# 16-head cross-attention: score matmuls from two row halves of the array, a reordered prologue, lasting key and value weight buffers

**Profiler page.** The page is one execution under the profiler, slowest core; times in us unless marked ns, Lnnn a source line. Parts: engine busy times, 40 slices in busy tenths (PEclk is TensorE's granted clock), DMA queues, the critical chain, the costliest instruction groups (busy, mean ns, idle before and its releaser), DMA issues. The chain is left out here.

```text
span 2172.7 us, 27976 instructions
## 1 busy us (share of the span) xinstructions
PE 1739.0 (80%) x9231; PEld 1075.0 (49%) x9235; DVE 1150.3 (53%) x1827; ACT 784.9 (36%) x1235; POOL 686.8 (32%) x481
## 2 busy tenths in 40 slices
PE   3757799999998796787769984996599999548993
PEld 1424444444445574535536662774344444337883
DVE  5685777778885576464433224555533344461103
ACT  4255344444444353583413323554011122541220
POOL 2311747888872200000011105000122344513441
PEclk9578899999999798898579995997699999768997
DMA  3001000000000000303701105004155677885444
GB/s 120 0 1 33 0 1 1 1 1 1 1 1 1 21 2 1 66 1 112 274 25 34 34 20 195 20 2 184 61 181 181 242 287 279 315 305 174 154 148 140
DMA packets 96117, 196.68 MB, mean 91 GB/s; under 512 B 18870, under 2 KB 58128, under 8 KB 95760
## 3 DMA queue, kind: packets, MB, share of 16 engines
q1 hardware_dynamic: 67552, 120.57, 15.1%
q0 software_dynamic: 22320, 74.47, 10.9%
q10 hardware_dynamic: 6144, 0.31, 0.2%
HBM read 131.61 MB, written 63.70 MB: 90 GB/s over the span
## 5 line engine op out<-in xcount | busy, mean ns | idle before, releaser
L2948 DVE COPY yb_l_gu<-y_ps_l_gu 128x1024 f32<-128x1024 f32 x78 | 95.5, 1224 | 191.8 <-PE y_ps_l_gu L2896 191.8
L1358 DVE TENSOR_REDUCE peak_l0nb<-aux_ps_l0nb 128x2 f32<-128x1024 f32 x123 | 149.7, 1217 | 78.1 <-PE aux_ps_l0nb L1128 77.9
L1283 ACT ACTIVATE probs_l0nb<-st_ps_l0nb 128x1024 f32<-128x1024 f32 x128 | 124.5, 1024 | 155.5 <-PE st_ps_l0nb L1156 155.5
L2896 PE MATMUL y_ps_l_gu<-w_up_l3w,xT_l_gu 128*128 x312 | 141.5, 597 | 6.4 <-issue 4.9
L2896 PE MATMUL y_ps_l_gu<-w_gate_l3g,xT_l_gu 128*128 x312 | 142.7, 601 | 0.6 <-ACT xT_l_gu L2919 0.6
L3044 PE MATMUL y_ps_l_down<-w_down_l3n,xT_l_down 128*128 x624 | 142.0, 381 | 0.0
L1169 PE MATMUL out_ps_l0nb<-probs_l0nb,v_l0nb 128*64 128x512 f32 x512 | 135.2, 618 | 0.0
L2562 POOL DMA_INDIRECT xb_l_gu<-xn_scratch,tokengate_l3w x39 | 37.1, 951 | 284.7 <-issue 193.1
L1387 DVE TENSOR_TENSOR total_l0nb<-probs_l0nb 128x1024 f32<-128x1024 f32 x64 | 123.6, 1931 | 4.1 <-ACT probs_l0nb L1283 3.2
L2919 ACT ACTIVATE xT_l_gu<-xT_ps_l_gu 128x256 f32<-128x256 f32 x78 | 29.7, 381 | 260.9 <-PE xT_ps_l_gu L2879 260.7
L3044 PEld LDWEIGHTS y_ps_l_down<-w_down_l3n,xT_l_down 128*128 128x128 f32 x624 | 116.4, 191 | 14.4
(11 more groups left out here) (596 smaller groups left out, 3838.3 us busy)
## 6 DMA issues: line engine op xcount, KB each, us to landing
l_y_gate<-yb_l_gu SPq DMA_DIRECT2D x39, 512.0 KB, 3.2
l_y_up<-yb_l_gu SPq DMA_DIRECT2D x39, 512.0 KB, 5.3
w_l2w<-L_ffn_w_dram SPq DMA_DIRECT2D x16, 1024.0 KB, 11.9
w_gate_l3g<-L_w_gateT_dram SPq DMA_DIRECT2D x8, 1024.0 KB, 14.4
w_up_l3w<-L_w_upT_dram SPq DMA_DIRECT2D x8, 1024.0 KB, 11.7
l_inter<-w_gate_l3g SPq DMA_DIRECT2D x16, 512.0 KB
w_down_l3n<-L_w_downT_dram SPq DMA_DIRECT2D x8, 1024.0 KB, 11.5
rows_l3o<-l_y_down SPq DMA_DIRECT2D x16, 256.0 KB, 5.8
```

The lines of the kernel that those rows point to most:

```text
L1283: nc.scalar.activation(probs[:, p % RING, :, :], st_ps[:, j, :, :], ACT.Exp, scale=DH ** -0.5)\
L1358: nc.vector.tensor_reduce(peak2[:, u % 2, r // 2, r % 2, :], row_banks(number)[0][:, :, :], AX.X, ALU.max).then_inc(aux_empty, 1)
L2896: last = nc.tensor.matmul(y_ps[:, j, n * WIDE:(n + 1) * WIDE], xT[:, j, c * P:(c + 1) * P], w[:, ds(e, 1), c, n * WIDE:(n + 1) * WIDE].rea ...
L2948: nc.vector.tensor_copy(yb[:, at, :], y_ps[:, (q * blocks + r) % 2, 0:DOUT]).then_inc(y_evac, 1)
```

**Old kernel.**

| | us |
|---|---|
| median of 3 runs | 2178.03 (2176.88 to 2178.04) |
| profiled execution, its own time | 2174.98 |
| its span in the trace | 2172.7 |
| TensorE matmul busy over the span | 1739.0 (80%) |
| VectorE busy | 1150.3 (53%) |
| ScalarE busy | 784.9 (36%) |
| GpSimd busy | 686.8 (32%) |
| layer 1: first load of the attention issued | 712.74 |
| layer 3: first load of the attention issued | 1333.73 |

**Task.**

```python
def _L1_xattn_ref(query, key_value, Wq, bq, Wk, bk, Wv, bv, Wo, bo):
    NUM_HEADS = 16
    CLAMP = 10000.0
    ...
    D = Cq // H                       # 16
    scale = D ** (-0.5)
    q = (query @ Wq + bq).reshape(B, Nq, H, D).transpose(0, 2, 1, 3)
    k = (key_value @ Wk + bk).reshape(B, Nkv, H, D).transpose(0, 2, 1, 3)
    v = (key_value @ Wv + bv).reshape(B, Nkv, H, D).transpose(0, 2, 1, 3)
    attn = jnp.einsum('bhqd,bhkd->bhqk', q, k) * scale
    attn = jnp.clip(attn, -CLAMP, CLAMP)
    attn = jax.nn.softmax(attn, axis=-1)
    attn = jnp.where(jnp.any(jnp.isnan(attn)), jnp.asarray(1.0 / Nkv, attn.dtype), attn)
    x = jnp.einsum('bhqk,bhkd->bqhd', attn, v).reshape(B, Nq, Cq)
    return x @ Wo + bo

# layer 3: the same without the clip and the isnan line
x = x + _L1_xattn_ref(_layernorm(x, axis=-1), ctx_768, ...)
...
x = x + _L3_xattn_ref(_layernorm(x, axis=-1), ctx_768, ...)
```

**Patch.** The score matmuls of a group are split by row halves: the product for heads 0 to 3 uses rows 0 to 63 and that for heads 4 to 7 rows 64 to 127, each of 308 columns as before, into the same two banks. A key matrix has 4 heads instead of 8, and `in_half`, the head mask folded over the halves, replaces the mask. TensorE waits for the key matrix of a group (`kbd_set`), for the values (`v_set`) and for `wq` (`wq_in`) by separate marks; the values are computed into another PSUM buffer; three of the four key matrices and the values are built by VectorE between the first groups; the means of layer 1 move to the end. `wkv`, `bqk` and `bv` live in buffers that last from layer 1 on; layer 3's are loaded during the combination that ends layer 2, and all of layer 1's by the sync queue. A few buffers of the routing stages move into `xnT`.

```diff
+def load_heads(nc, engine, S, A, layer):
+    h = S.heads
+    w_in, b_in = S.heads_in[layer]
+    engine.dma_start(h.wkv[:, 0, :, :], A[layer + "_Wk"]...).then_inc(w_in, 16)
+    engine.dma_start(h.wkv[:, 1, :, :], A[layer + "_Wv"]...).then_inc(w_in, 16)
+    with nc.allow_non_contiguous_dma(reason="biases, one per partition"):
+        engine.dma_start(h.bqk[:, 0, :], A[layer + "_bq"]...).then_inc(b_in, 16)
+        engine.dma_start(h.bqk[:, 1, :], A[layer + "_bk"]...).then_inc(b_in, 16)
+    engine.dma_start(h.bv[:, :], A[layer + "_bv"]...).then_inc(b_in, 16)
...
-            kbd = k2.sb("kbd", [P, DC, NB, HG, KV])
+            kbd = k2.sb("kbd", [P, DC, NB, HR, KV])
+            in_half = k2.sb("in_half", [P, HR])
...
             def _(sp):
-                sp.dma_start(wkv[:, 0, :, :], ...).then_inc(w_in, 16)
-                sp.dma_start(wkv[:, 1, :, :], ...).then_inc(w_in, 16)
-                sp.dma_start(wq[:, :, :], ...).then_inc(w_in, 16)
+                if guarded:
+                    load_heads(nc, sp, S, A, layer)
+                sp.dma_start(wq[:, :, :], ...).then_inc(wq_in, 16)
...
                 def scores(g):
                     t, m = divmod(g, 2)
                     pe.wait_ge(q_ready, t + 1)
+                    if g < 2 * NB:
+                        pe.wait_ge(kbd_set, g + 1)
+                    if g == 0:
+                        pe.wait_ge(kT_done, 2)
                     if g >= 2:
                         pe.wait_ge(shifted, g - 1)
-                    for n in range(2):
-                        last = nc.tensor.matmul(score_ps[:, g % 2, n, 0:4 * KV], qT[:, t % 2, m, :],
-                                                kbd[:, m, t % NB, 4 * n:4 * n + 4, :], start=True, stop=True)
+                    for j in range(RG):
+                        rows = slice(j * P // RG, (j + 1) * P // RG)
+                        last = nc.tensor.matmul(score_ps[:, g % 2, j, 0:HR * KV], qT[rows, t % 2, m, :],
+                                                kbd[rows, m, t % NB, :, :], start=True, stop=True)
...
                 def turn(g):
                     pe.wait_ge(exped, g + 1)
+                    if g == 0:
+                        pe.wait_ge(v_set, 1)
...
-                pe.wait_ge(v_done, 1)
-                if guarded:
-                    ...
-                    pe.wait_ge(v_done, 2)
-                pe.wait_ge(ready, 1)
+                pe.wait_ge(w_in, 32)
+                keys()
+                values_of_keys()
+                pe.wait_ge(wq_in, 16)
                 project(0)
                 scores(0)
...
                 back(G - 2)
+                if guarded:
+                    means()
                 back(G - 1)
...
+                step.done(nc.vector.tensor_reduce(in_half[:, :], S.headmask[:, :].rearrange("p (j a) -> p a j", a=HR), AX.X, ALU.add))
+                dve.wait_ge(kT_done, 1)
+                keys(0, 0)
                 project(0)
+                dve.wait_ge(kT_done, 2)
+                keys(1, 0)
                 shift(0)
                 project(1)
+                keys(0, 1)
+                keys(1, 1)
+                values_of_keys()
                 shift(1)
...
+            @block.sync
+            def _(sp):
+                load_heads(nc, sp, S, A, "L3_xattn")
```

More of the change, by code:

```diff
@@ L1589, in _ @@
             norm.last_dve(dve)
+def load_heads(nc, engine, S, A, layer):
+    h = S.heads
+    w_in, b_in = S.heads_in[layer]
+    engine.dma_start(h.wkv[:, 0, :, :], A[layer + "_Wk"].rearrange("(c p) n -> p c n", p=CP)).then_inc(w_in, 16)
+    engine.dma_start(h.wkv[:, 1, :, :], A[layer + "_Wv"].rearrange("(c p) n -> p c n", p=CP)).then_inc(w_in, 16)
+    with nc.allow_non_contiguous_dma(reason="biases, one per partition"):
+        engine.dma_start(h.bqk[:, 0, :], A[layer + "_bq"].rearrange("(c p) -> p c", p=P)).then_inc(b_in, 16)
+        engine.dma_start(h.bqk[:, 1, :], A[layer + "_bk"].rearrange("(c p) -> p c", p=P)).then_inc(b_in, 16)
+    engine.dma_start(h.bv[:, :], A[layer + "_bv"].rearrange("(a d) -> a d", a=1).to_broadcast([KV, D])).then_inc(b_in, 16)
 def heads_attention(nc, S, A, layer, guarded, load=None):
@@ L1598, in heads_attention @@
     HG = 8
+    RG = 2
+    HR = HG // RG
     G = 2 * NT
@@ L1615, in heads_attention @@
             wq = k2.sb("wq", [P, DC, D])
-            wkv = k2.sb("wkv", [CP, 2, 2, D])
-            bqk = k2.sb("bqk", [P, 2, DC])
-            bv = k2.sb("bv", [KV, D])
+            wkv, bqk, bv = S.heads.wkv, S.heads.bqk, S.heads.bv
+            w_in, b_in = S.heads_in[layer]
+            wq_in = k2.sem("wq_in")
             bo = k2.sb("bo", [P, D])
@@ L1635, in heads_attention @@
             back_ps = k2.ps("back_ps", [P, 4, P])
-            (w_in, b_in, ones_set, k_done, kT_done, v_done, ready, own, q_done, q_ready, scored, clipped, peaked, shifted, exped,
+            (ones_set, k_done, v_done, mean_done, kT_done, v_set, kbd_set, mean_set, own, q_done, q_ready, scored, clipped, peaked, shifted, exped,
              turned, evac, pv, oT_set, backed, rec, normed) = (
-                k2.sem(n) for n in ("w_in", "b_in", "ones_set", "k_done", "kT_done", "v_done", "ready", "own", "q_done", "q_ready",
+                k2.sem(n) for n in ("ones_set", "k_done", "v_done", "mean_done", "kT_done", "v_set", "kbd_set", "mean_set", "own", "q_done", "q_ready",
                                     "scored", "clipped", "peaked", "shifted", "exped", "turned", "evac", "pv", "oT_set", "backed",
@@ L1644, in _ @@
             def _(sp):
-                sp.dma_start(wkv[:, 0, :, :], A[layer + "_Wk"].rearrange("(c p) n -> p c n", p=CP)).then_inc(w_in, 16)
-                sp.dma_start(wkv[:, 1, :, :], A[layer + "_Wv"].rearrange("(c p) n -> p c n", p=CP)).then_inc(w_in, 16)
-                sp.dma_start(wq[:, :, :], A[layer + "_Wq"].rearrange("(c p) n -> p c n", p=P)).then_inc(w_in, 16)
+                if guarded:
+                    load_heads(nc, sp, S, A, layer)
+                sp.dma_start(wq[:, :, :], A[layer + "_Wq"].rearrange("(c p) n -> p c n", p=P)).then_inc(wq_in, 16)
                 sp.dma_start(bo[:, :], A[layer + "_bo"].rearrange("(a d) -> a d", a=1).to_broadcast([P, D])).then_inc(bo_in, 16)
@@ L1654, in _, with keys, values_of_keys, means @@
             def _(pe):
[L1655 to L1665, removed]
+                def keys():
+                    for m in range(DC):
+                        for c in range(2):
+                            last = nc.tensor.matmul(score_ps[:, 0, m, 0:NB * KV], wkv[:, 0, c, m * P:(m + 1) * P], S.ctxT[:, c, :],
+                                                    start=(c == 0), stop=(c == 1))
+                    last.then_inc(k_done, 1)
+                def values_of_keys():
+                    for b in range(NB):
+                        for c in range(2):
+                            last = nc.tensor.matmul(probT_ps[0:KV, 4 * b:4 * b + 2, :].rearrange("k h q -> k (h q)"),
+                                                    S.ctxT[:, c, b * KV:(b + 1) * KV], wkv[:, 1, c, :], start=(c == 0), stop=(c == 1))
+                    last.then_inc(v_done, 1)
+                def means():
+                    pe.wait_ge(evac, G)
+                    for b in range(NB):
+                        last = nc.tensor.matmul(probT_ps[:, 4 * b:4 * b + 2, :].rearrange("p h (x d) -> p (h x) d", d=DH),
+                                                S.ones[0:KV, :], v[:, b, :, 0:DH], start=True, stop=True)
+                    last.then_inc(mean_done, 1)
                 def project(t):
@@ L1745, in _ @@
             def _(act):
[L1746 to L1749, removed]
                 act.wait_ge(b_in, 48)
@@ L1779, in _ @@
                 take(G - 1)
+                if guarded:
+                    act.wait_ge(mean_done, 1)
+                    for b in range(NB):
+                        nc.scalar.activation(vmean[:, b, :], probT_ps[:, 4 * b:4 * b + 2, :].rearrange("p h q -> p (h q)"), ACT.Copy,
+                                             scale=1.0 / KV).then_inc(mean_set, 1)
             @block.gpsimd
@@ L1795, in _, with keys, values_of_keys @@
                 dve.wait_ge(b_in, 48)
[L1796 to L1804, removed]
-                    for b in range(NB):
[L1806 to L1815, removed]
+                def keys(m, b):
+                    nc.vector.tensor_tensor(kbd[:, m, b, :, :], kT[:, m, b * KV:(b + 1) * KV].unsqueeze(1).to_broadcast([P, HR, KV]),
+                                            in_half[:, :].unsqueeze(2).to_broadcast([P, HR, KV]), ALU.mult).then_inc(kbd_set, 1)
+                def values_of_keys():
+                    dve.wait_ge(v_done, 1)
+                    dve.wait_ge(ones_set, 2)
+                    for b in range(NB):
+                        last = nc.vector.tensor_tensor(v[:, b, :, 0:DH],
+                                                       probT_ps[0:KV, 4 * b:4 * b + 2, :].rearrange("k h (x d) -> k (h x) d", d=DH),
```

(24 more changed lines are left out.)

**After the run.** Run time went down by 1.1%.

The changed kernel takes 2153.36 us (median of 4 runs, 2150.70 to 2155.46) against 2177.45 us before (4 runs): a ratio of 0.9889 with a 95% interval of 0.9877 to 0.9901, 24 us faster. The profiled execution took 2154.26 us with a span of 2152.1 us, against 2174.98 and 2172.7.

A forecast was written before the change was run, and what follows sets the result against it. TensorE was taken to set the pace where the change acts, with VectorE and ScalarE's evacuation close behind in the first attention. 2178 - 27 (scores) - 14 (prologues) + 0.5 (means) = 2138 us, 2124 to 2156 in 8 of 10 cases.

The forecast's parts named there:

- Its upper end: Whole kernel: 2156 us, top of the 8-in-10 range, held for row halves that overlap only in part.
- the two row halves run side by side: Score matmuls of both attentions: two halves overlap as the adapter matmuls do, 0.52 ns a column instead of 1.01.
- up to 0.5 us a group, 27 us in all: Scores: 1.25 us a group becomes about 0.75, at most 32 us over 64 groups; taken as 13 plus 14 us.
- the forecast's 3.57: Steady stretches of both attentions before the change: one of each attention's 32 groups takes about 3.57 us.
- a rate from the adapter matmuls: Adapter matmuls, alternating between row halves: 34.3 us for 128 of 512 columns, 0.52 ns a column, applied to the scores.
- VectorE would hold the first attention at 3.1 us a group: First attention: VectorE at 2.8 to 2.9 us and ScalarE's evacuation round leave 3.1 to 3.15 a group, gaining 13 us.
- the prologues give 14 us: Starts of both attentions: 9 us gained in the second and 5 in the first.
- 5 and 9 were forecast: Prologue gains: 5 us in the first attention, still waiting for its loads; 9 in the second after VectorE's deferred work.
- the 10 us that were forecast for the second: Second attention's prologue: first query projection near 1340.3 instead of 1350.1, 10 us earlier.
- 1 or 2 us for this in the second attention: Second attention: VectorE's deferred matrices and values return 1 or 2 us of the 10 gained.
- thinner work might cost the full clock in the steady stretches, up to 48 us: Steady stretches: at half clock a group takes up to 3 us more; a quarter of 64 groups, ending at 2186 us.
- the 0.5 us forecast: End of the first attention: the means moved there return 0.5 us.

**Why the time fell by 24 us and not by 40.**

The forecast was 2138 us (2124 to 2156); the kernel takes 2153.4. Direction and range held, but the sum was made of one term far too large, one too small and one that was missing. That the time fell into the range is in part luck. Its upper end was kept for row halves that overlap only in part, and they overlap fully. The halves gave 16 us less than forecast and some 10 us more were lost elsewhere; 6 us more from the prologues made up for part of it.

**That the two row halves run side by side: right.** With both products on the same half each group took 0.51 us more, and a second pair behind the first took 0.52 us, half of the 1.03 us that two full-row products need.

**That this gives up to 0.5 us a group, 27 us in all: wrong, and this is the step that failed.** It gave 0.165 us a group: one took 3.68 us before (73.67 for twenty; the forecast's 3.57 stands in no row) and 3.52 after. With the score products put back over all rows and everything else kept, the kernel took 2163.9 us, so the halves are worth 10.5 us. The main cause is what TensorE pays where it goes from 128-row work to 64-row work and back, once in every group. These are the same two groups in both timelines, first of the kernel before (start us, us, what):

```profile
1403.19 1.13 PE L1674 MATMUL mixed_ps_L_xattna<-xnT,wq_L_xattna 128*128 128x128 f32 x8 [0.53 <-ACT oT_L_xattna L1770]
1404.16 1.20 PE L1684 MATMUL score_ps_L_xattna<-kbd_L_xattna,qT_L_xattna 128*128 128x308 f32 x4
1405.19 1.04 PE L1693 MATMUL probT_ps_L_xattna<-ident,probs_L_xattna 128*77 128x128 f32 x8
1406.16 0.65 PE L1704 MATMUL mixed_ps_L_xattna<-probT_L_xattna,v_L_xattna 77*32 77x128 f32 x16
1406.74 0.44 PE L1714 MATMUL back_ps_L_xattna<-ident,oT_L_xattna 128*128 128x128 f32 x2
1407.01 1.20 PE L1684 MATMUL score_ps_L_xattna<-kbd_L_xattna,qT_L_xattna 128*128 128x308 f32 x4
1408.05 1.04 PE L1693 MATMUL probT_ps_L_xattna<-ident,probs_L_xattna 128*77 128x128 f32 x8
```

Then of the changed kernel:

```profile
1403.06 1.13 PE L1700 MATMUL mixed_ps_L_xattna<-xnT,wq_L_xattna 128*128 128x128 f32 x8 [0.53 <-ACT oT_L_xattna L1796]
1404.12 0.79 PE L1715 MATMUL score_ps_L_xattna<-kbd_L_xattna,qT_L_xattna 64*128 64x308 f32 x4
1404.84 1.10 PE L1726 MATMUL probT_ps_L_xattna<-ident,probs_L_xattna 128*77 128x128 f32 x8
1405.87 0.64 PE L1737 MATMUL mixed_ps_L_xattna<-probT_L_xattna,v_L_xattna 77*32 77x128 f32 x16
1406.44 0.44 PE L1747 MATMUL back_ps_L_xattna<-ident,oT_L_xattna 128*128 128x128 f32 x2
1406.81 0.79 PE L1715 MATMUL score_ps_L_xattna<-kbd_L_xattna,qT_L_xattna 64*128 64x308 f32 x4
1407.53 1.10 PE L1726 MATMUL probT_ps_L_xattna<-ident,probs_L_xattna 128*77 128x128 f32 x8
```

Read the starts, not the durations. Before, the next work began 1.03 to 1.04 us after the scores did, while the row says 1.20: their last 0.17 us ran under the transposes. Now it begins after 0.72 us, and the pair by itself is 0.52: 0.20 us pass before the transposes may start. The transposes take 1.03 instead of 0.97 us to the values. And the scores start 0.37 us behind the last transposes back instead of 0.27, or 1.06 behind the projection instead of 0.97. Together 0.20 + 0.06 + 0.10 = 0.36 us a group, which leaves 0.52 - 0.36 = 0.16 of the gain, the measured figure. The Trainium skill, "TensorEngine Tiling (Array Packing)", Key Properties, says that a change of tiling mode, other than one of tile, drains TensorE. The trace agrees, and puts 0.36 us on the way there and back in this loop.

TensorE's weight loads show the same passage. These are the loads for the first scores and transposes above, of the kernel before:

```profile
1404.05 0.82 PEld L1684 LDWEIGHTS score_ps_L_xattna<-kbd_L_xattna,qT_L_xattna 128*128 128x128 f32 x4
1404.94 1.06 PEld L1693 LDWEIGHTS probT_ps_L_xattna<-ident,probs_L_xattna 128*77 128x77 f32 x8
```

and of the changed one:

```profile
1404.12 0.30 PEld L1715 LDWEIGHTS score_ps_L_xattna<-kbd_L_xattna,qT_L_xattna 64*128 64x128 f32 x4
1404.84 0.87 PEld L1726 LDWEIGHTS probT_ps_L_xattna<-ident,probs_L_xattna 128*77 128x77 f32 x8 [0.42 <-issue]
```

Before, the first weights of the scores were loaded from 0.11 us and those of the transposes from 0.25 us ahead of their first matmul, while the work before them still ran. With the halves both start with their matmul: the first weights are no longer loaded behind the work before.

The forecast used a rate from the adapter matmuls (0.52 ns a column instead of 1.01) and took it off the busy time. That rate was right for the columns; it says nothing on the starts of the neighbours, which is where the passage between the tilings is paid.

**That VectorE would hold the first attention at 3.1 us a group: not reached.** Twenty groups take 70.38 us in both attentions, 3.52 a group, with VectorE busy for 73.0 of 90 us in one and 54.6 in the other. TensorE still sets the pace.

**That the prologues give 14 us: right in kind, too small.** With full-row scores, so by the prologue and loads alone, the attentions took 125.3 and 117.7 us from the last copy of the norm ahead of them to VectorE's last maxima, against 133.6 and 129.8 before: 8.3 and 12.1 us, where 5 and 9 were forecast. The first query projection starts 9.7 us behind the last copy of the norm in the first attention, where it was 18.5, and 6.2 in the second, where it was 17.3: the 10 us that were forecast for the second were 11. What the forecast left out is the clock. These are stretches of the first attention of the kernel before (window, length, busy us and instructions of PE, PEld, DVE, ACT and POOL, granted clock, DMA share, GB/s):

```profile
724.00:730.00 6.00, 2.37 (x5) 1.17 (x4) 5.46 (x8) 0.00 (x0) 6.00 (x6) 0.50 0.00 0
730.00:733.00 3.00, 2.07 (x8) 1.78 (x8) 0.79 (x3) 0.00 (x0) 2.21 (x4) 0.50 0.00 0
733.00:736.00 3.00, 2.99 (x8) 2.28 (x9) 0.54 (x1) 0.00 (x0) 0.00 (x0) 0.50 0.00 0
```

and of the changed kernel:

```profile
718.00:722.00 4.00, 3.94 (x13) 3.24 (x14) 0.64 (x2) 1.40 (x3) 0.18 (x1) 0.50 0.72 181
722.00:724.00 2.00, 2.00 (x7) 1.39 (x6) 0.00 (x0) 0.55 (x1) 2.00 (x4) 0.50 0.00 0
724.00:726.00 2.00, 1.48 (x10) 1.29 (x11) 0.67 (x2) 0.00 (x0) 2.00 (x4) 0.80 0.00 0
726.00:728.00 2.00, 2.00 (x16) 1.38 (x14) 1.61 (x3) 0.00 (x0) 2.00 (x3) 1.00 0.00 0
```

Before, TensorE worked 2.37 of the 6 us in which VectorE built the key matrices, and its first projection and scores still ran at a granted clock of 0.50, 1.2 GHz: the first scores took 2.42 us, where a full-row pair at 1.00 takes 1.20. Now keys, values and projection follow each other without a gap, the clock rises while the projection runs, and the first scores take 0.79 us, as everywhere at 1.00, 2.4 GHz. With full-row scores the first projection took 1.06 us in both attentions against 2.07 and 2.05 before, and the first scores 1.30 against 2.42. From these rows an estimate: the clock gives 2.1 us in each attention.

Against that, the key matrices and values deferred into the first groups stretch them: with full-row scores 112.2 and 109.0 us passed from the first to the last maxima, against 109.2 and 107.5 before. The forecast had 1 or 2 us for this in the second attention, where it is 1.4; in the first it is 3.0. Loading layer 3's keys early is worth 5.1 us of its attention in the trace (117.0 us with the load at the attention's start, 111.9 with the early one), though the two kernels' times (2153.6 and 2153.4 us) don't tell them apart.

**That thinner work might cost the full clock in the steady stretches, up to 48 us: it did not.** Both steady stretches of the changed kernel, 90 us each, were granted 1.00.

**What was missing: transfers elsewhere got longer.** In the traces of all six kernels with the lasting buffers the store behind layer 2's expert weights landed 52.8 to 53.9 us after their first issue, against 50.4 and 50.8 in the two without, and the up layer took 152.5 to 155.5 us against 149.5 and 149.9. ScalarE waits for that store, and TensorE's weight loads wait for gathered rows in the up layer, 11.5 us in all in the changed kernel against 5.8 before. So 2 to 3.5 us come back at the store and 3 to 6 in the up layer. First the kernel before, then the changed one:

```profile
1016.43 1.81 SPq L2302 DMA_DIRECT2D w_l2w<-L_ffn_w_dram  x3
...
1066.82 1.09 ACT L141 ACTIVATE ln_xn_l2x<-x_res,ln_offset_l2x,ln_rstd_l2x 128x256 f32<-128x256 f32 x2 [4.13 <-DMA xn_scratch<-ln_xn_l2x]
```

```profile
1006.83 1.62 SPq L2334 DMA_DIRECT2D w_l2w<-L_ffn_w_dram  x3
...
1059.86 1.09 ACT L141 ACTIVATE ln_xn_l2x<-x_res,ln_offset_l2x,ln_rstd_l2x 128x256 f32<-128x256 f32 x2 [9.49 <-DMA xn_scratch<-ln_xn_l2x]
```

Ahead of the store it is the rate that fell. These are 10 us of layer 2's weight loads, 30 us behind their first issue, before and then changed (last three: clock, DMA share, GB/s):

```profile
1046.43:1056.43 10.00, 7.67 (x20) 4.80 (x20) 7.71 (x21) 4.19 (x7) 0.00 (x0) 0.50 1.09 386
```

```profile
1036.83:1046.83 10.00, 8.73 (x22) 5.01 (x21) 7.64 (x26) 5.30 (x10) 0.00 (x0) 0.50 1.09 348
```

The DMA engines are equally busy and move 10% less. All six kernels with the lasting buffers have 348 or 349 GB/s there, and both without them 386, so this goes with the kernels and is hardly chance.

Two causes were tried and fell. The kernel before with its routing buffers moved into `xnT` took 2179.3 against 2177.4 us (ratio 1.0004, 0.9994 to 1.0013), with short transfers; the changed kernel with 32 bytes of padding, which restores the later buffers' addresses modulo 64, took 2150.4 us with the long ones. Nor is it the early load of layer 3's keys: with that load back at the attention's start the store landed after 53.6 us and the up layer took 155.5. What lengthens them stays open: the 5152 bytes by which later buffers moved, or the bias loads on the other queue, weren't tried by themselves.

The means moved to the end of the first attention cost more than the 0.5 us forecast: from the last maxima to VectorE's copy of the isnan mark 18.9 us pass instead of 17.7. VectorE's last normalised output comes 0.7 us later there, counted the same way, behind the means on TensorE; the other 0.5 lie in the wait for GpSimd's reduction of the mark.

**The sum by what was measured,** in the profiled executions: -10.7 us for the row halves (forecast -27), -20.4 for the two prologues with what they defer (forecast -14), +4.8 between the attentions, of which 1.2 is the end of the first one and 2.6 the wait for the store (forecast 0.5), +2.1 ahead of the first attention and -2.2 from the second to the gate layer, both unexplained, +5.0 in the up layer and +0.9 behind it (forecast 0). That comes to -20.5 us, the difference of the two spans (20.6); the medians differ by 24.1.

**What to carry to other kernels.**

Splitting a product over row halves doubled its rate here, but the passage between tilings cost a fixed time: 0.36 us for there and back against 0.52 us saved. A second pair behind the first took only its own 0.52 us, so by an estimate from these figures two pairs standing together would save 0.68 us instead of 0.16 for one. Tiled matmuls belong together, and the price is read from the starts of the neighbouring work, not from busy times. In a prologue, let TensorE's work run on without gaps: here the wait for VectorE's key matrices cost its own length, and what followed it ran at half the clock. When time comes back far from the change, look at stretches that wait for transfers first.

**What the runs showed of the hardware.**

A VectorE operation with both inputs in SBUF was stretched by GpSimd additions at the same time. The first attention's subtraction, which takes 0.80 us otherwise, took 1.27 us in the changed kernel while GpSimd added biases:

```profile
721.82 12.23 POOL L1820 TENSOR_TENSOR x_res<-x_res,bo_L_xattna 128x256 f32<-128x256 f32 x16 [4.85 <-DMA bo_L_xattna<-L_xattn_bo_dram]
...
728.31 1.27 DVE L1862 TENSOR_TENSOR probs_L_xattna<-probs_L_xattna,peak_L_xattna 128x616 f32<-128x616 f32 x1
```

The Trainium skill, "SBUF — State Buffer", section on SBUF's two separate sides, says that the port pair shared by the two is an exclusive lock and that a VectorE operation with two SBUF inputs takes it against a GpSimd operation that reads SBUF. The trace agrees in kind: the clip and the maxima beside it, with one tensor input each, kept their 0.80 us, and so did the second attention's subtraction, which reads the scores from PSUM, during the same additions there.

Stretches whose code was untouched differed by up to 3 us between the traces: the time to the norm ahead of attention 1 was 711.4 to 714.4 us over the traces. Effects of that size are read from marks inside the stretch and not from the total.
